# The second routing of a two-layer kernel: counts ahead of the shared expert's products, and two jobs handed from VectorE to ScalarE

## Chip, cores and metric

One core of a Trainium2 chip. The metric is the device time of one execution in microseconds (us), the median over several runs.

## What is computed

A tensor x of 8 batches of 512 tokens of width 128 (4096 tokens in all) goes through two layers. The first is attention plus a mixture of experts. The second is a state-space block plus a mixture of 16 gated experts, of which each token uses one. The change lies in the second mixture:

```python
x = hidden_states.reshape(-1, h)
logits = x @ w_router.T
_, top_idx = jax.lax.top_k(logits, TOP_K)              # TOP_K = 1, E = 16
mask = jax.nn.one_hot(top_idx, E, dtype=logits.dtype).sum(axis=1)
scores = jax.nn.sigmoid(logits) * mask
masked_inputs = scores.T[:, :, None] * x[None, :, :]
gate_up = jnp.einsum('eth,ehf->etf', masked_inputs, gate_up_proj)
gate, up = jnp.split(gate_up, 2, axis=-1)
expert_out = jnp.einsum('etf,efh->eth', up * jax.nn.silu(gate), down_proj)
shared = jax.nn.silu(x @ w_gate.T) * (x @ w_up.T) @ w_down.T
out = shared + expert_out.sum(axis=0)
```

## The kernel before

The kernel is a row of stages. Each is a block with one instruction stream per engine (TensorE, VectorE, ScalarE, GpSimd, called POOL in the profile, and SP, which issues DMAs). Engines synchronize by semaphores inside a block, and a barrier stands between blocks. Layer 1's stages are `norm_and_mix`, `route` (with tag "b" here), `expert_tiles`, `step_sizes` and `state_space`; `store_acc` ends the kernel. In the profile of before, `route` runs from about 853.6 us on and `expert_tiles` from 926.7 us on.

`route` is used by both layers; the second call passes a `SharedGated` object as `gated`. It does two jobs side by side.

The routing proper, on VectorE: with P = 128 tokens in partitions, NT = 32 tiles of tokens and E = 16 experts, it takes the largest logit of each token (kept in `bgate`), the first expert that has it (`pick`, copied to `chosen`), and casts the picks to bf16 (`picked`). TensorE counts them with two matmuls (`count()`: `p_rank`, ranks inside a tile; `p_total`, totals by expert and tile). VectorE copies the totals (L946), scans them (L947), and works out each token's row in the table of experts' inputs (L949 to L960, `slot`, in the trace `bslot_sb`). Every VectorE step of this chain increments the semaphore `chain` and waits for itself. L967 to L970 give each tile of the table its expert (`owner`). POOL fills constant tables first (L849 to L858), for which VectorE waits with `tables`.

The rows: every token's normed row `xn` (128 partitions x 32 tiles x 128) is multiplied by its score, Sigmoid of the largest logit, in place. In the kernel before this is `scale` on VectorE, one instruction for the first 4 tiles and one for the other 28, each followed by an increment of `scaled`. POOL scatters the rows into the table in HBM, one indirect DMA for each of the 32 tiles (`scatter_rows`, L51): the first 4 after `scaled` is 1, the other 28 after it is 2. It then waits for all to land. SP meanwhile loads the experts' weights.

The shared expert, `SharedGated`, in B = 8 batches of L = 512 tokens: `turn_weights` transposes its three weight matrices on TensorE, and VectorE keeps each from PSUM (`keep_weights`, L2250). For each batch `hidden` computes the gate and the up half on TensorE (the second batch's gate half waits for the first Silu, its up half for the first product), `act` applies Silu on ScalarE (L2237), `hide` multiplies the two on VectorE (L2264), `output` is the second product on TensorE, and `add_out` adds it to the accumulator (L2269). The order on each engine is written out by hand. On VectorE it is: weights, picks, `hide(0)`, cast, `hide(1)`, `add_out(0)`, totals, scan, slots, scaling, and then the other batches. On TensorE: weights, hidden(0), hidden(1), output(0), counts, hidden(2), and so on.

Of the kernel before, what the change touches and what calls it, by code (L numbers as in the profile page):

```python
# [7 lines left out]
ALU = mybir.AluOpType  # L8
# [766 lines left out]
def route(nc, R, tag, w, E, K, TILES, logits=None, shared=None, gated=None):  # L775
# [4 lines left out]
    with ExitStack() as own:  # L780
# [63 lines left out]
        @block.gpsimd  # L844
        def _(pool):
            exact = dict(allow_small_or_imprecise_dtypes=True)
            if logits is not None:
                nc.gpsimd.memset(R["zeros"][:], 0.0).then_inc(zeros_set, 1)
            nc.gpsimd.iota(e_no[:], [[0, NT], [1, E]], base=0, channel_multiplier=0, **exact).then_inc(tables, 1)  # L849
            nc.gpsimd.memset(ones[:], 1.0).then_inc(tables, 1)  # L850
            nc.gpsimd.memset(reset[:], 1.0).then_inc(tables, 1)
            pool.wait_ge(tables, 3)
            nc.gpsimd.memset(reset[:, :, 0], 0.0).then_inc(tables, 1)

            nc.gpsimd.affine_select(out=below[:], in_=ones[:], compare_op=ALU.is_gt, fill=0.0, base=0,
                                    pattern=[[1, P]], channel_multiplier=-1).then_inc(tables, 1)
            nc.gpsimd.iota(t_rows[:], [[0, E], [P, NT]], base=0, channel_multiplier=0, **exact).then_inc(tables, 1)
            nc.gpsimd.iota(tile_no, [[1, TILES], [0, E]], base=0, channel_multiplier=0, **exact).then_inc(tables, 1)  # L858
            if shared is not None:
                shared.pool(pool)  # L860
            if gated is not None:
                gated.scatter(pool)

        @block.tensor
        def _(pe):
            def count():
                pe.wait_ge(tables, 7)
                pe.wait_ge(picked_set, 1)
                nc.tensor.matmul(p_rank[:], below[:], picked[:], start=True, stop=True)
                nc.tensor.matmul(p_total[:], ones[:], picked[:], start=True, stop=True).then_inc(counted, 1)  # L870

            if gated is not None:
                gated.turn_weights(pe)

                gated.hidden(pe, 0, True)
                gated.hidden(pe, 1, False)
                gated.output(pe, 0, 0, True)
                count()
                gated.hidden(pe, 2, False)
                gated.output(pe, 1, 1, True)  # L880
                with pe.Fori(1, B // 2 - 1) as i:
                    for u in range(2):
                        gated.hidden(pe, i * 2 + u + 1, False)
                        gated.output(pe, i * 2 + u, u, False)
                gated.hidden(pe, B - 1, False)
                gated.output(pe, B - 2, 0, False)
                gated.output(pe, B - 1, 1, False)
            else:
                shared.turn_biases(pe)
                done = 0  # L890
                for b in range(B):

                    more = {2: EARLY_SCORES // 3, 3: EARLY_SCORES - EARLY_SCORES // 3, 6: 18, 7: 18}.get(b, 0)
                    shared.products(pe, b, b % 2, b == 0, scores=(done, done + more))
                    done += more
                    if b == 3:
                        count()
                shared.first_scores(pe, done, H * T)
                shared.biases(pe)

        @block.vector
        def _(dve):
            steps = Chain(dve, chain)

            def step(ins):
                steps.add(ins)
                steps.settle()
# [2 lines left out]
                return x.unsqueeze(2).to_broadcast([P, NT, E])  # L910

            tt, stt = nc.vector.tensor_tensor, nc.vector.scalar_tensor_tensor
            if gated is not None:
                gated.keep_weights(dve)
            if logits is not None:
                step(nc.vector.tensor_reduce(top[:, 0], logits, AX.X, ALU.max))
                tt(w, logits, by_row(top[:, 0]), ALU.subtract).then_inc(shifted, 1)
# [6 lines left out]
            for k in range(K):  # L924
                step(nc.vector.tensor_reduce(gate[:, k], values, AX.X, ALU.max))
                step(tt(is_max[:], values, by_row(gate[:, k]), ALU.is_equal))

                step(stt(out=key[:], in0=is_max[:], scalar=-2.0 * E, in1=e_no[:], op0=ALU.mult, op1=ALU.add))
                step(nc.vector.tensor_reduce(first_key[:], key[:], AX.X, ALU.min))
                step(tt(pick[:, k], key[:], by_row(first_key[:]), ALU.is_equal))  # L930
                if k < K - 1:

                    step(stt(out=left[:], in0=pick[:, k], scalar=-4.0, in1=values, op0=ALU.mult, op1=ALU.add))
                    values = left[:]
                step(nc.vector.tensor_copy(chosen[:], pick[:, 0]) if k == 0 else
                     tt(chosen[:], chosen[:], pick[:, k], ALU.add))
                if gated is not None:
                    gated.hide(dve, 0, 0, True)
            nc.vector.tensor_copy(picked[:], chosen[:].rearrange("p t e -> p e t")).then_inc(picked_set, 1)
            if shared is not None:  # L940
                shared.first_maxima(dve, 0, EARLY_SCORES)
            else:
                gated.hide(dve, 1, 1, True)
                gated.add_out(dve, 0, 0)
            dve.wait_ge(counted, 1)
            step(nc.vector.tensor_copy(total[:], p_total[:]))  # L946
            step(nc.vector.tensor_tensor_scan(run[:].rearrange("p e t -> p (e t)"), reset[:].rearrange("p e t -> p (e t)"),  # L947
                                              total[:].rearrange("p e t -> p (e t)"), 0.0, ALU.mult, ALU.add))
            step(tt(over[:], run[:, :, NT - 1:NT].to_broadcast([P, E, NT]), t_rows[:], ALU.is_gt))  # L949
            step(nc.vector.tensor_reduce(tiles[:], over[:], AX.X, ALU.add))  # L950
            step(nc.vector.tensor_tensor_scan(cum[:], ones[:, 0:E], tiles[:], 0.0, ALU.mult, ALU.add))
# [7 lines left out]
                step(nc.vector.tensor_reduce(slot_f[:, k], prod[:], AX.X, ALU.add))  # L959
            step(nc.vector.tensor_copy(slot[:], slot_f[:]))  # L960
            if gated is not None:
                gated.scale(dve)
                gated.hide(dve, 2, 0, False)
                gated.add_out(dve, 1, 1)
                gated.hide(dve, 3, 1, False)
                gated.add_out(dve, 2, 0)
# [1191 lines left out]
    sp.dma_start(raw[:, 2], A["w_down"].rearrange("d (c p) -> d c p", p=P)).then_inc(w_in, 16)  # L2158


class SharedGated:

    def __init__(self, nc, own, A, R):
        def sb(name, shape):
            return own.enter_context(nc.sbuf_tensor("v_" + name, shape, F32))

        def ps(name, shape):
            return own.enter_context(nc.psum_tensor("v_" + name, shape, F32))  # L2170

        self.nc, self.A, self.R, self.CF = nc, A, R, A["w_gate"].shape[0] // P
        CF = self.CF
        self.score = sb("score", [P, NT])
        self.raw = shared_raw(A, R)
        self.wT = sb("wT", [P, 3, CF, P])
        self.sil = sb("sil", [P, CF, L])
        self.hid = sb("hid", [P, 2, CF, L])
        self.p_h = ps("p_h", [P, 2, CF, L])
        self.p_o = ps("p_o", [P, 2, T, D])  # L2180
        self.p_w = self.p_o[:, 0].rearrange("p t d -> p (t d)")[:, 0:CF * P].rearrange("p (c q) -> p c q", c=CF)
        (self.w_turned, self.w_kept, self.gate_done, self.up_done, self.sil_done, self.hid_done, self.o_done,
         self.o_added, self.scored, self.scaled, self.scattered, self.loaded) = (
            nc.alloc_semaphore("v_" + n) for n in ("w_turned", "w_kept", "gate_done", "up_done", "sil_done", "hid_done", "o_done",
                                                   "o_added", "scored", "scaled", "scattered", "loaded"))
# [5 lines left out]
        loads = 1 + load_second(sp, self.R, "b", self.A["down"], self.loaded)  # L2191
        sp.wait_ge(self.loaded, 16 * loads)

    def scatter(self, pool):
        for n, tiles in enumerate((range(T), range(T, NT))):
            pool.wait_ge(self.scaled, n + 1)
            scatter_rows(self.nc, self.R, "b", self.R["bslot"], tiles, self.scattered)
# [31 lines left out]
    def act(self, act, best):  # L2229
# [3 lines left out]
        def batch(b, first):  # L2233
# [2 lines left out]
                act.wait_ge(self.hid_done, b)  # L2236
            nc.scalar.activation(self.sil[:], self.p_h[:, 0], ACT.Silu).then_inc(self.sil_done, 1)  # L2237

        batch(0, True)
        batch(1, False)  # L2240
        act.wait_ge(best, 1)
        nc.scalar.activation(self.score[:], R["bgate"][:, 0], ACT.Sigmoid).then_inc(self.scored, 1)
        batch(2, False)
        with act.Fori(3, B) as b:
            batch(b, False)

    def keep_weights(self, dve):
        for m in range(3):
            dve.wait_ge(self.w_turned, m + 1)
            self.nc.vector.tensor_copy(self.wT[:, m], self.p_w).then_inc(self.w_kept, 1)  # L2250

    def scale(self, dve):

        dve.wait_ge(self.scored, 1)
        for part in (slice(0, T), slice(T, NT)):
            xn, score = self.R["xn"][:, part], self.score[:, part]
            self.nc.vector.tensor_tensor(xn, xn, score.unsqueeze(2).to_broadcast(xn.shape), ALU.mult).then_inc(self.scaled, 1)

    def hide(self, dve, b, u, first):
        dve.wait_ge(self.up_done, b + 1)  # L2260
# [154 lines left out]
```

## Time and profile before

| | |
|---|---|
| median of 3 runs | 1546.57 us (1544.96 to 1547.42) |
| profiled execution, its own time | 1548.7 us |
| span of that execution | 1547.0 us, 22131 instructions |
| busy share of the span: TensorE, VectorE, ScalarE, POOL | 79%, 72%, 59%, 46% |
| mean granted TensorE clock | 0.928 of full speed |

The profile is of one execution. The shares are averages over stages that differ; what a change inside one stage is worth has to be read from that stage, from the waits that end last there. "Granted clock" is the share of TensorE's full speed that the chip allowed in a stretch.

### The profile page before, as it was taken

The page shows a single profiled execution, that of the slowest core. Times are in us where ns is not written, and L with a number is a line of the kernel's source. Part 1 is how long each engine was busy: PE and PEld are TensorE (multiplying, and loading weights), DVE is VectorE, ACT ScalarE, POOL GpSimd, SP SyncE. Part 2 cuts the span into 40 slices and gives each one's busy share as a digit, 9 for nine tenths or more (in the row PEclk, how much of TensorE's full clock was granted, in tenths as well). Part 3 has the DMA queues.
Part 4 walks back from the last instruction along what each step waited for, and adds up shares of the span by engine and source line. Part 5 has one row for each costly group of instructions (what it writes and reads, how often), then busy time and mean ns, then how long its engine had stood idle before and what let it go on. Part 6 is the DMA issues. An engine that isn't in the chain of part 4 may idle for free. (4 is left out here: it accounts for less than half of the span.)

```text
span 1547.0 us, 22131 instructions
## 1 busy us (share of the span) xinstructions
PE 1218.3 (79%) x6564; PEld 657.2 (42%) x6564; DVE 1120.3 (72%) x1812; ACT 908.4 (59%) x1481; POOL 712.9 (46%) x634
## 2 busy tenths in 40 slices
PE   4769868888299978885399759977688887888886
PEld 2435412222099912221154339944344443444443
DVE  7767778888255478885431626568799999999996
ACT  3533147777188867776033213477777777777773
POOL 3221076651000063760110360057789788878884
PEclk9789989999699999999599888989799999999999
DMA  3448012442234422421111513210000000000001
GB/s 117 157 142 264 22 43 88 136 130 68 54 106 131 117 75 60 101 61 19 49 49 50 173 46 88 72 43 28 1 1 1 1 1 1 0 0 0 1 0 55
DMA packets 133761, 98.68 MB, mean 64 GB/s; under 512 B 27503, under 2 KB 119873, under 8 KB 133665
## 3 DMA queue, kind: packets, MB, share of 16 engines
q1 hardware_dynamic: 125473, 80.73, 17.9%
q0 software_dynamic: 8192, 16.79, 3.6%
q8 instruction: 46, 0.75, 0.2%
q14 instruction: 50, 0.41, 0.1%
HBM read 48.76 MB, written 40.24 MB: 58 GB/s over the span
## 5 line engine op out<-in xcount | busy, mean ns | idle before, releaser
L2088 DVE TENSOR_TENSOR_SCAN y_h<-y_p_da,y_dbu 128x512 f32<-128x512 f32 x256 | 297.7, 1208 | 28.4 <-ACT y_p_da L2039 14.4
L677 ACT ACTIVATE pr<-p_r 128x1024 f32<-128x1024 f32 x256 | 259.9, 1023 | 95.9 <-PE p_r L588 92.8
L699 DVE TENSOR_REDUCE nmax_sb<-p_r 128x2 f32<-128x1024 f32 x224 | 263.5, 1219 | 34.9 <-PE p_r L565 32.7
L1953 PE MATMUL y_p_y<-y_hc,ident_sb 128*128 128x512 f32 x512 | 244.9, 601 | 12.1 <-DVE y_yz L2112 11.6
L1883 POOL TENSOR_TENSOR y_dbu<-y_du,y_bs 128x512 f32<-128x512 f32 x192 | 239.4, 1271 | 30.3 <-ACT y_bs L2006 23.2
L2039 ACT ACTIVATE y_p_da<-y_dl,A_neg_sb 128x512 f32<-128x512 f32 x256 | 173.2, 688 | 72.6 <-DVE y_h L2088 69.9
L61 POOL DMA_INDIRECT hold_sb<-a_answers,aslot_sb x96 | 91.0, 948 | 160.2 <-POOLq L1013 131.6
L598 PE MATMUL p_o<-pr,va 128*32 128x512 f32 x1024 | 138.1, 612 | 17.5 <-ACT pr L677 9.0
L1873 POOL TENSOR_TENSOR y_hc<-y_h,y_cs 128x512 f32<-128x512 f32 x96 | 126.7, 1341 | 49.5 <-ACT y_cs L2030 49.5
L1953 PEld LDWEIGHTS y_p_y<-y_hc,ident_sb 128*128 128x128 f32 x512 | 95.1, 193 | 90.6 <-issue 71.0
L565 PE MATMUL p_r<-ks_sb,qs_sb 48*128 48x512 bf16 x448 | 88.7, 392 | 34.2 <-ACT pr L677 26.1
L588 PE MATMUL p_r<-qs_sb,ks_sb 64*128 64x512 bf16 x512 | 99.3, 391 | 18.7 <-DVE nmax_sb L699 17.2
L51 POOL DMA_INDIRECT a_table<-hold_sb,aslot_sb x96 | 92.8, 966 | 28.9 <-issue 28.9
L2098 DVE TENSOR_TENSOR y_hc<-y_h,y_p_c 128x1024 f32<-128x1024 f32 x80 | 95.5, 1195 | 0.0
L588 PEld LDWEIGHTS p_r<-qs_sb,ks_sb 64*128 64x128 bf16 x512 | 23.9, 93 | 160.9 <-DVE nmax_sb L699 123.4
L1169 DVE COPY aw1t<-hold_sb 128x256 f32 x112 | 32.9, 294 | 76.2 <-PE ap_h L1091 49.5
L507 POOL TENSOR_TENSOR acc_sb<-acc_sb,att 128x512 f32<-128x512 f32 x8 | 10.2, 1272 | 149.7 <-DMA att<-heads_out 149.7
L1153 ACT ACTIVATE ahid<-ap_h,ab1t 128x128 f32<-128x128 f32 x224 | 67.2, 374 | 11.1 <-PE ap_h L1091 6.8
L1921 PE MATMUL y_p_b<-y_bs,y_duT 128*128 128x128 f32 x256 | 38.8, 297 | 41.0 <-ACT y_bs L2012 41.0
L1091 PE MATMUL ap_h<-axT,aw1t 128*128 128x128 f32 x448 | 69.8, 281 | 0.0
L1101 PE MATMUL ap_y<-aw2t,ahid 128*128 128x128 f32 x448 | 67.7, 275 | 0.0
L1091 PEld LDWEIGHTS ap_h<-axT,aw1t 128*128 128x128 f32 x448 | 60.8, 198 | 0.0
(288 smaller groups left out, 2275.4 us busy)
## 6 DMA issues: line engine op xcount, KB each, us to landing
a_table<-zeros_sb SPq DMA_DIRECT2D x1, 7168.0 KB, 32.9
axs<-a_table SPq DMA_DIRECT2D x28, 256.0 KB, 2.8
a_answers<-ay SPq DMA_DIRECT2D x28, 256.0 KB, 2.2
hold_sb<-in_L_ffn_gate_up_proj SPq DMA_DIRECT2D x1, 4096.0 KB, 13.7
q_parts<-qk_p SPq DMA_DIRECT2D x8, 384.0 KB, 2.6
k_parts<-qk_p SPq DMA_DIRECT2D x8, 384.0 KB, 3.3
qs_sb<-q_parts SPq DMA_DIRECT2D x32, 96.0 KB
ks_sb<-k_parts SPq DMA_DIRECT2D x32, 96.0 KB
```

Source lines behind the costliest of these rows:

```text
L51: nc.gpsimd.indirect_dma_start(out=R[tag + "table"], out_offset=bass.IndirectOffsetOnAxis(ap=slot[:, k, t:t + 1], axis=0), in_=R["xn"][:, ...
L588: last = nc.tensor.matmul(p_r[:, bank("st", p), y], k[:, t * P:(t + 1) * P], q, start=True, stop=True)
L598: last = nc.tensor.matmul(p_o[VW * y:VW * (y + 1)], va[:, u, t, y % 2 * HH + 2 * g + y // 2], pr[:, w % 2, y], start=t == 0, stop=t == T - ...
L677: nc.scalar.activation(pr[:, w % 2, 2 * x:2 * x + 2], p_r[:, bank("st", 2 * w + x)], ACT.Exp).then_inc(exp_done, 1)
L699: nc.vector.tensor_reduce(nmax[:, t, h:h + HQ + 1:HQ], p_r[:, bank("max", p)], AX.X, ALU.max, negate=True).then_inc(max_done, 1)
L1091: last = nc.tensor.matmul(p_h[n][:, c], w1[:, n, c * P:(c + 1) * P], xT[:, u % 2, n * P:(n + 1) * P], start=True, stop=True)
L1873: nc.gpsimd.tensor_tensor(hc[:, n % 4, c], h[:, n % 4, c], cs[:], ALU.mult).then_inc(hc_pool, 1)
L1883: nc.gpsimd.tensor_tensor(dbu[:, n % 2, c], du[:, u, c], bs[:, n % 2], ALU.mult).then_inc(dbu_done, 1)
L1953: nc.tensor.matmul(p_y[:, c], R["ident"][:], hc[:, n % 4, c], start=n == 0, stop=n == NS - 1).then_inc(y_sum, 1)
L2039: nc.scalar.activation(p_da[:, c], dl[:, u, c], ACT.Exp, scale=R["A_neg"][:, c, n:n + 1]).then_inc(da_done, 1)
L2088: nc.vector.tensor_tensor_scan(h[:, n % 4, c], p_da[:, c], dbu[:, n % 2, c], 0.0, ALU.mult, ALU.add).then_inc(h_done, 1)
L2098: nc.vector.tensor_tensor(hc[:, n % 4], h[:, n % 4], p_c[:, n % 2].unsqueeze(1).to_broadcast([P, NC, L]), ALU.mult).then_inc(hc_done, 1)
```

## The change

`turn_weights`' results are kept by ScalarE instead of VectorE. On VectorE the cast and the totals with their scan now come before `hide(1)`; the cast stands ahead of `hide(0)`. The first `add_out` comes after the slots. On TensorE the counts stand between the first and the second `hidden`. The Sigmoid stands behind ScalarE's first Silu, and ScalarE scales the rows, one instruction of 128x128 for each tile: 4 before the second Silu, 28 behind it. Its other batches are unrolled. POOL waits in addition for step 18 of the chain, the cast of the slots.

```diff
@@ route, POOL @@
-                gated.scatter(pool)
+                gated.scatter(pool, chain, gated.slot_at)
@@ route, TensorE @@
                 gated.hidden(pe, 0, True)
+                count()
                 gated.hidden(pe, 1, False)
                 gated.output(pe, 0, 0, True)
-                count()
                 gated.hidden(pe, 2, False)
@@ route, VectorE @@
-            if gated is not None:
-                gated.keep_weights(dve)
...
-                if gated is not None:
-                    gated.hide(dve, 0, 0, True)
             nc.vector.tensor_copy(picked[:], chosen[:].rearrange("p t e -> p e t")).then_inc(picked_set, 1)
...
             else:
-                gated.hide(dve, 1, 1, True)
-                gated.add_out(dve, 0, 0)
+                gated.hide(dve, 0, 0, True)
             dve.wait_ge(counted, 1)
...
+            if gated is not None:
+                gated.hide(dve, 1, 1, True)
             step(tt(over[:], run[:, :, NT - 1:NT].to_broadcast([P, E, NT]), t_rows[:], ALU.is_gt))
...
             if gated is not None:
-                gated.scale(dve)
+                assert steps.n == gated.slot_at
+            if gated is not None:
+                gated.add_out(dve, 0, 0)
                 gated.hide(dve, 2, 0, False)
                 gated.add_out(dve, 1, 1)
@@ SharedGated @@
-    def scatter(self, pool):
+    def scatter(self, pool, chain, slot_at):
+        pool.wait_ge(chain, slot_at)
         for n, tiles in enumerate((range(T), range(T, NT))):
...
+        for m in range(3):
+            act.wait_ge(self.w_turned, m + 1)
+            nc.scalar.activation(self.wT[:, m], self.p_w, ACT.Copy).then_inc(self.w_kept, 1)
         batch(0, True)
-        batch(1, False)
         act.wait_ge(best, 1)
         nc.scalar.activation(self.score[:], R["bgate"][:, 0], ACT.Sigmoid).then_inc(self.scored, 1)
-        batch(2, False)
-        with act.Fori(3, B) as b:
+        act.wait_ge(self.scored, 1)
+        self.scale(act, range(T))
+        batch(1, False)
+        self.scale(act, range(T, NT))
+        for b in range(2, B):
             batch(b, False)
...
+    def scale(self, act, tiles):
+
+        for t in tiles:
+            last = self.nc.scalar.activation(self.R["xn"][:, t], self.R["xn"][:, t], ACT.Copy, scale=self.score[:, t:t + 1])
+        last.then_inc(self.scaled, 1)
```

## Rows read from the trace of the kernel before

**Rows 1.** the waits from 853 to 931 us: total, times, longest (us)
```profile
POOL b_table L51 <- DVE xn_second L2257: 21.1, 1, 21.1
...
PE bp_x L1081 <- DMA bxs<-b_table: 18.7, 1, 18.7
```

**Rows 2.** timeline, POOL and SP, scatters: start, length (us), instruction
```profile
878.07 4.45 POOL L51 DMA_INDIRECT b_table<-xn_second,bslot_sb  x1 [21.13 <-DVE xn_second L2257]
882.82 0.97 POOL L51 DMA_INDIRECT b_table<-xn_second,bslot_sb  x1 [0.30 <-issue]
...
889.18 1.44 POOL L51 DMA_INDIRECT b_table<-xn_second,bslot_sb  x1 [0.30 <-issue]
...
921.43 0.97 POOL L51 DMA_INDIRECT b_table<-xn_second,bslot_sb  x1 [0.31 <-issue]
926.75 0.37 SPq L1056 DMA_DIRECT2D bxs<-b_table  x1
```

**Rows 3.** two stretches: engines busy, granted clock, DMA share, GB/s
```profile
874.00:876.00 2.00, 1.76 (x5) 0.45 (x3) 1.93 (x3) 0.00 (x0) 0.00 (x0) 1.00 0.00 0
...
911.60:929.60 18.00, 0.00 (x0) 0.00 (x0) 1.19 (x5) 0.00 (x0) 8.36 (x9) 0.55 0.20 62
```

**Rows 4.** scaling of the rows: count, ns min/median/max, starts
```profile
L2257 DVE TENSOR_TENSOR xn_second<-xn_second,v_score x2: 693/2288/3883, 877.1 to 877.7; 128x512 f32<-128x512 f32 x1, 128x3584 f32<-128x3584 f32 x1
```

**Rows 5.** the timeline of VectorE through the routing
```profile
856.28 0.42 DVE L2250 COPY v_wT<-v_p_o 128x256 f32<-128x256 f32 x1 [0.78 <-PE v_p_o L2206]
856.97 0.69 DVE L925 TENSOR_REDUCE bgate_sb<-logits_sb 128x32 f32<-128x512 f32 x1 [0.27 <-POOL btile_no L858]
...
860.59 0.43 DVE L935 COPY bchosen_sb<-bpick 128x512 f32<-128x512 f32 x1
863.27 1.22 DVE L2264 TENSOR_TENSOR v_hid<-v_sil,v_p_h 128x1024 f32<-128x1024 f32 x1 [2.25 <-PE v_p_h L2216]
...
866.64 1.22 DVE L2264 TENSOR_TENSOR v_hid<-v_sil,v_p_h 128x1024 f32<-128x1024 f32 x1 [1.65 <-PE v_p_h L2216]
...
869.03 0.68 DVE L946 COPY btotal<-bp_total 128x512 f32<-128x512 f32 x1
...
871.01 0.69 DVE L949 TENSOR_TENSOR bt_rows<-brun,bt_rows 128x512 f32<-128x512 f32 x1
...
876.87 0.18 DVE L960 CAST bslot_sb<-bslot_f 128x32 int32<-128x32 f32 x1
...
882.62 0.68 DVE L2269 TENSOR_TENSOR acc_sb<-acc_sb,v_p_o 128x512 f32<-128x512 f32 x1
...
888.84 0.95 DVE L967 TENSOR_TENSOR btile_no<-btile_no,bcum 128x768 f32<-128x768 f32 x1
```

**Rows 6.** ScalarE by form, the nearest copy from PSUM of 128x256
```profile
L1147 ACT ACTIVATE bsil<-bp_h 128x256 f32<-128x256 f32 x48 | 18.5, 385 | 35.5 <-PE bp_h L1091 34.6 <-DVE bhid L1181 1.0
```

**Rows 7.** the timeline of ScalarE, and four diagonal copies of a later stage
```profile
860.58 1.02 ACT L2237 ACTIVATE v_sil<-v_p_h 128x1024 f32<-128x1024 f32 x1 [7.21 <-PE v_p_h L2216]
...
865.97 1.28 ACT L2242 ACT_TABLE_LOAD   x1
867.26 0.23 ACT L2242 ACTIVATE v_score<-bgate_sb 128x32 f32<-128x32 f32 x1
...
1095.32 1.28 ACT L2012 ACTIVATE y_bs<-ident_sb,b_col_sb 128x128 f32<-128x128 f32 x4
```

**Rows 8.** the timeline of TensorE and its weight loads around the counts
```profile
864.54 0.38 PEld L2216 LDWEIGHTS v_p_h<-xnT_second,v_wT 128*128 128x128 f32 x2 [0.48 <-DVE v_hid L2264]
...
868.23 0.38 PE L869 MATMUL bp_rank<-bpicked,bbelow 128*128 128x512 bf16 x1
...
868.66 3.60 PE L2216 MATMUL v_p_h<-xnT_second,v_wT 128*128 128x512 f32 x8
```

**Rows 9.** the timeline of POOL, first scatter of the first layer
```profile
202.88 1.23 POOL L51 DMA_INDIRECT a_table<-hold_sb,aslot_sb  x1 [0.19 <-issue]
```

**Rows 10.** page: granted TensorE clock in 40 slices (tenths)
```profile
PEclk9789989999699999999599888989799999999999
```

More of the change, by code:

```diff
@@ L2158, in load_shared_gated @@
     sp.dma_start(raw[:, 2], A["w_down"].rearrange("d (c p) -> d c p", p=P)).then_inc(w_in, 16)
+SLOT_AT = 18
 class SharedGated:
@@ L2174, in __init__ @@
         self.score = sb("score", [P, NT])
+        self.slot_at = SLOT_AT
         self.raw = shared_raw(A, R)
@@ L2237, in batch @@
             nc.scalar.activation(self.sil[:], self.p_h[:, 0], ACT.Silu).then_inc(self.sil_done, 1)
+        for m in range(3):
+            act.wait_ge(self.w_turned, m + 1)
+            nc.scalar.activation(self.wT[:, m], self.p_w, ACT.Copy).then_inc(self.w_kept, 1)
         batch(0, True)
-        batch(1, False)
         act.wait_ge(best, 1)
         nc.scalar.activation(self.score[:], R["bgate"][:, 0], ACT.Sigmoid).then_inc(self.scored, 1)
-        batch(2, False)
-        with act.Fori(3, B) as b:
-            batch(b, False)
[L2247 to L2257, printed above, removed]
+        act.wait_ge(self.scored, 1)
[3 more added lines that the diff above has]
+        for b in range(2, B):
+            batch(b, False)
+    def scale(self, act, tiles):
+        for t in tiles:
+            last = self.nc.scalar.activation(self.R["xn"][:, t], self.R["xn"][:, t], ACT.Copy, scale=self.score[:, t:t + 1])
+        last.then_inc(self.scaled, 1)
     def hide(self, dve, b, u, first):
```

## The prediction

> **What bounds the kernel now.** The chain that ended last covers only the close of the last stage, so the stage of the change has to be read from its own waits. The stages of layer 1 follow each other across barriers: none starts before every engine has left the one before. I therefore first look for what ends this stage last, in the waits between 853 us (routing starts) and 931 us (the expert tiles run). Two long ones matter: TensorE waits 18.7 us for the first tiles loaded from the table, and POOL waits 21.1 us for the scaled rows before it can scatter any [rows 1]. The timeline of POOL and SP joins them [rows 2]: 32 scatters run from 878.07 to 922.40 (921.43 + 0.97), and SP issues the first tile load at 926.75. Two scatters are usually 1.27 us apart (0.97 long, 0.30 of issue). The tail of 4.35 us (last landing and barrier) does not depend on the routing. Meanwhile TensorE runs nothing from 911.6 to 929.6 [rows 3]: the shared expert ended 11 us before the scatters. So POOL's scatters set the end of the stage, and the end is worth exactly what their train starts earlier or runs shorter.
>
> Two things in that train are not scatter work. Its first scatter takes 4.45 us where the next takes 0.97 [rows 2]. VectorE was just then scaling the last 28 tiles of rows: the long one of its two scalings takes 3.88 us from 877.7 [rows 4], so it ends near 881.6, and the scatter ends 0.95 later, at 882.52. Smaller: the scatter at 889.18 takes 1.44, while VectorE combined two SBUF tiles from 888.84 to 889.79 [rows 2, 5]. I read both as POOL held back while VectorE reads two operands from SBUF. The price of the first is 4.45 - 0.97 = 3.48 us, that of the second 0.47.
>
> The rest is the path to the slots on VectorE [rows 5]: the picks start at 856.97, held by POOL's last table, and the last one (L935) ends at 861.02. Then come batch 0's gated product (863.27, waits for TensorE), the cast, batch 1's product (866.64), an addition, the copy of the totals at 869.03, and the prefix sums. The slots are cast at 876.87 and ready at 877.05.
>
> **The change, part by part.**
>
> Weights kept by ScalarE. Three copies of 0.42 us leave VectorE, the last over at 856.70 [rows 5]. ScalarE's nearest read of 128x256 from PSUM takes 0.385 us [rows 6]. The picks don't move, since POOL's table releases them at 856.97. TensorE's first product hangs on the third copy; I take it as unmoved. Bounds: 0.1 us gained (3 x 0.035) to 0.6 lost (0.62 each, as for 620 columns at the Silu's 1.02 for 1024 [rows 7]). ScalarE is otherwise idle until 860.58.
>
> Cast and counts ahead. The cast moves from behind the product to 861.02, inside VectorE's wait for TensorE: nothing. The two counting matmuls now stand between hidden(0) and hidden(1); they take 868.66 - 868.23 = 0.43 us [rows 8], up to 0.86 at half the clock. Behind them on TensorE is hidden(1). Its first half reads no result of VectorE; its second half was held by batch 0's product and started at 864.54 after a wait of 0.48 [rows 8], so most of the 0.43 disappears there. It starts about 0.2 us later, and batch 1's product can be read at 866.64 + 0.2 = 866.85. The counts are there by 863.7 to 864.2, before VectorE is through with batch 0's product (863.27 + 1.22 = 864.49).
>
> Totals and scan. They now follow that product at once: from the copy of the totals to the next step took 871.01 - 869.03 = 1.98 us, so 864.49 + 1.98 = 866.47. The copy no longer stands behind batch 1's product and the addition.
>
> Batch 1's product, moved behind the scan. It needs TensorE (866.85) and ScalarE's Silu of batch 1. ScalarE's order is now: Silu of batch 0, over at 861.60; table load 1.28, 862.90; Sigmoid 0.23, 863.15; a wait for its own result, some 0.1; four scaled copies. For these the nearest row is the same form in a later stage: four in 1.28 us, so 0.30 apart and 0.39 long [rows 7]. That makes 864.5. Then the table back, 1.28 (the code lets this Silu wait for VectorE's product, which is over at 864.49: no delay), 865.8; Silu 1.02, 866.8. Both inputs arrive at nearly one time. I allow 0.2 for ScalarE's own waits: the product starts at 867.1 and ends at 868.3.
>
> To the slots. From L949 to the end of the cast took 877.05 - 871.01 = 6.04 us: 868.35 + 6.04 = 874.4. The scaled rows of the first batch have been ready since 864.5, so POOL waits for the slots alone. Before, the scatter began 0.3 us after its releaser (the first scaling, 877.1 + 0.69 = 877.77, against 878.07) [rows 2, 4]. It now begins at 874.7, against 878.07: 3.4 us earlier. Taken with the bounds above (weights 0.6 later, ScalarE 0.5 later, or all slack kept) 2.3 to 3.6.
>
> Scaling off VectorE. The 3.88 us instruction is gone, and what VectorE runs next to the first scatters (an addition, a gated product) reads one operand from SBUF and one from PSUM; such an addition from 882.62 to 883.30 left the scatter at 882.82 at its 0.97 [rows 2, 5]. Gain 3.48 us. Against it: the first scatter of layer 0 took 1.23 us [rows 9], 0.27 more than the others. I take half, 0.1. The 0.47 at the later scatter stays, its instructions being unchanged.
>
> Does the second part of the scaling arrive in time? ScalarE starts it after the Silu at 866.9: 28 x 0.30 = 8.4, done at 875.3. The fifth scatter needs it at 874.7 + 4 x 1.27 = 879.8. It is covered by 4.5 us; without that cover a late ScalarE would hold the train one for one. Behind the 28 copies stands Silu of batch 2 (876.3), for which TensorE's hidden(3) and VectorE wait. That product was at 881.5 before, now it is near 876.5, so the shared expert ends about 5 us earlier, near 906, and stays hidden behind a train that ends near 915.6. SP's weight loads for the tiles are through by 874 (DMA share 0.00 in the stretch after it [rows 3]), before the first scatter at 874.7.
>
> Here a page of the Trainium skill speaks against me. SBUF — State Buffer, section "Who interferes with whom", has an elementwise operation of two tensors, both in SBUF, delay GpSimd's reads, but not the making of DMA descriptors (marked there as inferred). By that rule the 3.48 us would have another cause and the gain would be 3.4, not 6.8. The trace disagrees: the 4.45 us scatter ends 0.95 us after VectorE's.
>
> **Sum.** 3.4 + 3.5 - 0.1 = 6.8 us; I take 6.6, leaning a little to the late side of ScalarE. The profiled execution, 1548.7 us with a span of 1547.0, would become 1542.1 and 1540.4. It lay 2.1 us above the median of the runs, 1546.57; against that median the forecast is 1540.0.
>
> **The rivals.**
>
> (a) The long first scatter was not VectorE's doing (first use, something in the queue). For it: layer 0's first scatter is also longer, by 0.27; against it: 0.27 is not 3.48. Then 3.4 us remain: 1543.2. The rule of the Trainium skill above (SBUF — State Buffer) would give the same.
>
> (b) The gain is given back behind the stage. TensorE's idle stretch before the tiles (911.6 to 929.6, mean clock 0.55) keeps its length, both of its ends moving by 5 to 7 us, so the tiles should start as cold. But the granted clock varies over the last third of the run [rows 10], and a phase that falls otherwise could cost 3 to 4 us: about 1543.5.
>
> (c) ScalarE's scaled copies are slow and the train starves at its fifth scatter: slower than before. The place is the second wait for scaled rows. The price is 28 d - 12.9 us, with d the distance of two copies, less the 6.8 gained; it decides from d = 0.70 us, and at 0.85 the result is 1546.6 + 4.1 = 1550.7. Against it: 0.30 in the nearest row, and the cover of 4.5 us.
>
> (d) The change doesn't advance the slots, because batch 1's product, now waiting in the middle of the chain for Silu, starts as late as the old chain did (ScalarE late by 3 us or more). Then 3.5 us from the scaling remain: 1543.1. Both table loads are in the sum already, and a third costs only 1.3.
>
> **How the numbers follow.** A measurement of this kernel can't tell less than 0.2% (3.1 us) from no change. Forecast, gain 5 to 8.3 us, 1538.3 to 1541.6: 0.78. (a) and (d), near 1543.2, together 0.10, split about evenly by the 3.1 us. (b) 0.09, a third of it still faster. (c) 0.03. That gives faster 0.86, same 0.11, slower 0.03. The range goes from 1538.2 to 1543.3, which takes in (a) and leaves out (c) and about half of (b).
>
> **What would show it.** First scatter at 874.4 to 875.8 and 0.97 to 1.25 us long; (a) if it is still over 3. L946 at 864.5, batch 1's product near 867.1, the slots near 874.4; (d) if that product starts after 869. ScalarE's row copies 0.30 apart, and no gap in front of the fifth scatter; (c) if there is one. Shared expert over near 906. First tile load at 919.9 to 920.5, and from there to the end of the span the same 620.3 us (1547.0 - 926.75) as before, within 1.5; (b) if it is longer. The prediction is wrong above all if POOL's pace isn't 1.27 us any more, or if the stretch behind the stage changes by more than the stage does.

## The result and the profile after

The changed kernel takes 1537.1 us (1535.85 to 1539.14, 3 runs) against 1546.57: ratio 0.9942, 95% interval 0.992 to 0.9965. With more runs of each kernel the ratio was 0.9936 (0.9923 to 0.9948), 9.9 us of 1547.33. The profiled span is 1534.1 us against 1547.0.

Three points split those 12.9 us: the stage's first POOL instruction (853.65 before, 852.14 after), SP's first tile load (926.75 and 916.94), and the end. Ahead of the stage, where nothing was changed, 1.5 us are gone; in the stage 73.10 - 64.80 = 8.3; behind it 620.25 - 617.16 = 3.1.

The waits of the stage, as [rows 1]: TensorE's wait for the tiles is as long as it was, POOL's for the rows 4.6 us shorter. The profile puts POOL's wait down to a scaled copy on ScalarE, the last of the 28, which ended at 871.83. The first scatter needs only the first four, done by 860.76, and the slots, ready at 871.60 (871.42 + 0.18); it starts 0.29 behind the slots, so the slots are what it waited for.

```profile
PE bp_x L1080 <- DMA bxs<-b_table: 18.9, 1, 18.9
...
POOL b_table L51 <- ACT xn_second L2259: 16.5, 1, 16.5
```

POOL and SP, as [rows 2]. The first scatter begins 19.75 us after the stage's start (before 24.42) and takes 1.07 us instead of 4.45. The distance of 1.27 and the tail of 5.33 us from the last scatter's start to SP's load are unchanged. The train from first start to last takes 39.72 us, before 43.36.

```profile
871.89 1.07 POOL L51 DMA_INDIRECT b_table<-xn_second,bslot_sb  x1 [16.47 <-ACT xn_second L2259]
873.27 0.97 POOL L51 DMA_INDIRECT b_table<-xn_second,bslot_sb  x1 [0.30 <-issue]
...
879.63 1.17 POOL L51 DMA_INDIRECT b_table<-xn_second,bslot_sb  x1 [0.30 <-issue]
...
911.61 0.97 POOL L51 DMA_INDIRECT b_table<-xn_second,bslot_sb  x1 [0.31 <-issue]
916.94 6.34 SPq L1055 DMA_DIRECT2D bxs<-b_table  x5
```

VectorE, as [rows 5]. The picks hang on the table as before and nothing stops the chain until batch 1's product at 864.40, which waits 1.28 us.

```profile
855.46 0.69 DVE L923 TENSOR_REDUCE bgate_sb<-logits_sb 128x32 f32<-128x512 f32 x1 [12.66 <-POOL btile_no L858]
...
859.54 0.59 DVE L935 CAST bpicked<-bchosen_sb 128x512 bf16<-128x512 f32 x1
860.05 1.22 DVE L2267 TENSOR_TENSOR v_hid<-v_sil,v_p_h 128x1024 f32<-128x1024 f32 x1
861.18 0.69 DVE L941 COPY btotal<-bp_total 128x512 f32<-128x512 f32 x1
861.90 1.22 DVE L942 TENSOR_TENSOR_SCAN brun<-breset,btotal 128x512 f32<-128x512 f32 x1
864.40 1.22 DVE L2267 TENSOR_TENSOR v_hid<-v_sil,v_p_h 128x1024 f32<-128x1024 f32 x1 [1.28 <-PE v_p_h L2220]
865.54 0.68 DVE L946 TENSOR_TENSOR bt_rows<-brun,bt_rows 128x512 f32<-128x512 f32 x1
...
871.42 0.18 DVE L957 CAST bslot_sb<-bslot_f 128x32 int32<-128x32 f32 x1
...
879.01 0.95 DVE L966 TENSOR_TENSOR btile_no<-btile_no,bcum 128x768 f32<-128x768 f32 x1
880.00 0.95 DVE L967 TENSOR_REDUCE bowner_f<-btile_no 128x48 f32<-128x768 f32 x1
```

ScalarE, as [rows 7]: the last weight copy, the table load, the four scaled copies, the load back, Silu of batch 1, the 28 others (8.28 us, so 0.30 apart) and Silu of batch 2.

```profile
854.43 0.38 ACT L2245 ACTIVATE v_wT<-v_p_o 128x256 f32<-128x256 f32 x1 [0.53 <-PE v_p_o L2210]
...
857.93 1.28 ACT L2248 ACT_TABLE_LOAD   x1
...
859.48 1.28 ACT L2259 ACTIVATE xn_second<-xn_second,v_score 128x128 f32<-128x128 f32 x4
861.34 1.28 ACT L2241 ACT_TABLE_LOAD   x1 [0.58 <-DVE v_hid L2267]
862.63 1.02 ACT L2241 ACTIVATE v_sil<-v_p_h 128x1024 f32<-128x1024 f32 x1
863.55 8.28 ACT L2259 ACTIVATE xn_second<-xn_second,v_score 128x128 f32<-128x128 f32 x28
871.73 1.01 ACT L2241 ACTIVATE v_sil<-v_p_h 128x1024 f32<-128x1024 f32 x1
```

TensorE: hidden(0) in one piece of 3.70 us, then 1.72 us without work, then the counts, released by the cast.

```profile
854.86 3.70 PE L2220 MATMUL v_p_h<-xnT_second,v_wT 128*128 128x512 f32 x8 [0.47 <-ACT v_wT L2245]
860.28 0.38 PE L869 MATMUL bp_rank<-bpicked,bbelow 128*128 128x512 bf16 x1 [1.72 <-DVE bpicked L935]
```

That is the first surprise. The mean granted clock over hidden(0) (one row per stretch: its length, busy time and instructions of TensorE, its weight loads, VectorE, ScalarE and POOL, then the clock, DMA share, GB/s) was 0.58 in the kernel before, most of it at the lower of the two levels, and 1.00 in the changed kernel:

```profile
857.00:863.20 6.20, 6.20 (x9) 2.62 (x10) 3.84 (x6) 1.02 (x1) 0.00 (x0) 0.58 1.01 384
```

```profile
855.00:858.50 3.50, 3.50 (x8) 1.30 (x8) 2.90 (x5) 1.60 (x2) 0.42 (x1) 1.00 1.03 400
```

The second surprise lies some 450 us later, in the state-space stage. In the kernel before ScalarE once stood still for 2.07 us with nothing to wait for but its own next instruction ("issue"), and VectorE's scan waited 2.40 us for it:

```profile
1306.11 0.60 ACT L2024 ACTIVATE y_duT<-y_p_s 128x512 f32<-128x512 f32 x1 [1.11 <-PE y_p_s L1935]
1308.78 1.30 ACT L2039 ACTIVATE y_p_da<-y_dl,A_neg_sb 128x512 f32<-128x512 f32 x2 [2.07 <-issue]
1309.50 2.34 DVE L2088 TENSOR_TENSOR_SCAN y_h<-y_p_da,y_dbu 128x512 f32<-128x512 f32 x2 [2.40 <-ACT y_p_da L2039]
```

The changed kernel's trace has no such wait of ScalarE. Nor does it load instructions there. Of the DMA queues from 1300 to 1400 us (packets, MB, share), first the kernel before, then the changed one, whose whole DMA traffic in that stretch is nothing:

```profile
q14 instruction: 6, 0.05, 0.2%
```

```profile
DMA packets 0, 0.00 MB, mean 0 GB/s; under 512 B 0, under 2 KB 0, under 8 KB 0
```

One of the six packets falls inside ScalarE's wait of the kernel before (1306.71 to 1308.78):

```profile
q14 instruction: 1, 0.01, 1.3%
```

### The profile page after: what moved, and what is told of

It reads as the page before. It is cut to its first block and busy times, and to the rows that moved or that the text cites. A ratio compares the mean times of both kernels' runs of the same rounds, so it can differ in the third digit from the quotient of the medians.

```text
span 1534.1 us, 22146 instructions
## 1 busy us (share of the span) xinstructions
PE 1220.0 (80%) x6564; PEld 658.8 (43%) x6564; DVE 1111.1 (72%) x1807; ACT 919.2 (60%) x1516; POOL 708.8 (46%) x634
## 5 line engine op out<-in xcount | busy, mean ns | idle before, releaser
L1944 PE MATMUL y_p_c<-hold_sb 96*128 96x512 bf16 (+1 forms) x128 | 50.5, 394 | 13.7 <-DVE y_hc L2097 13.7
```

## Experiments

Each ran beside the kernel before on the same chip. In the table, "load" is the first tile load after the stage's first POOL instruction, "behind" the span from that load to the end, "fetch" ScalarE's longest wait for its own next instruction in the state-space stage, and "clock" the level at hidden(0), all from one profile each. Comments in the diffs are notes to the reader.

| kernel | ratio, 95% interval | load, us | behind, us | fetch, us | clock |
|---|---|---|---|---|---|
| before (first profile) | | 73.10 | 620.3 | 2.1 | half |
| before again | 0.9999 (0.9989 to 1.0008) | 73.18 | 621.3 | 2.1 | half |
| weights alone | 0.9998 (0.9987 to 1.0009) | 70.33 | 622.9 | 2.3 | full |
| scaling alone | 0.9945 (0.9932 to 0.9959) | 68.75 | 618.1 | none | half |
| change, scaling back | 0.9977 (0.9967 to 0.9987) | 68.68 | 622.3 | 2.2 | full |
| change, weights back | 0.9930 (0.9917 to 0.9942) | 64.78 | 617.1 | none | full |
| change (first profile) | 0.9942 (0.9920 to 0.9965) | 64.80 | 617.2 | none | full |
| change again | 0.9936 (0.9923 to 0.9948) | 64.83 | 620.0 | none | mixed |
| change, held 8.5 us | 0.9994 (0.9984 to 1.0004) | 73.30 | 620.2 | none | full |
| before, 32 copies | 0.9978 (0.9969 to 0.9987) | 73.16 | 616.8 | none | half |
| before, 8 copies | 1.0006 (0.9997 to 1.0015) | 70.43 | 622.2 | 2.1 | full |
| change, 32 copies | 0.9955 (0.9941 to 0.9969) | 66.38 | 620.9 | 2.1 | half |
| before, TensorE busy | 1.0002 (0.9993 to 1.0012) | 70.67 | 622.8 | 2.1 | full |
| further ahead | 0.9918 (0.9904 to 0.9933) | 63.70 | 620.4 | none | half |

**The kernel before, again.** No edit.

> The kernel before, unchanged, as a second look. Ratio to before 1.000 within 0.2%. Theory A (the clock in the first product of the shared expert is a matter of the execution, not of the kernel): a second profile may show hidden(0) at the full clock, and then the first gated product on VectorE waits less and the scatters begin at 21.8 to 24.4 us after the stage's first POOL instruction. Theory B (ScalarE's faster handover of the weights keeps the clock up): hidden(0) again at half the clock, 6.4 us, and the first scatter again 24.4 us after the stage's start (878.07 - 853.65).

Again half the clock and 73.2 us, which looked like theory B, until the next runs.

**The changed kernel, again.** No edit.

> The changed kernel, unchanged, in more rounds. Of the 12.9 us by which its first profiled span was shorter, 8.3 lie in the stage, 1.5 before it and 3.1 behind it. If only the stage counts, the ratio is 1 - 8.3/1546.6 = 0.9946; if the forecast of 6.6 was right and the rest chance, 0.9957; if what lies behind the stage is systematic too, 0.9926 or less. Theory A: the first scatter begins 19.7 to 21.5 us after the stage's start, varying with the clock. Theory B: again 19.75.

The interval holds 8.3 us and also 10; it can't tell them apart. The stage was 64.83 us again, at a mixed clock. But the stretch behind it took 620.0 us, not 617.2: one profile of this kernel can be 2.8 us from another there.

**Weights alone.**

```diff
 (kernel before)
-                gated.keep_weights(dve)
+        for m in range(3):      # in act
+            act.wait_ge(self.w_turned, m + 1)
+            nc.scalar.activation(self.wT[:, m], self.p_w, ACT.Copy).then_inc(self.w_kept, 1)
```

> The kernel before with the three weight copies moved to ScalarE alone. Forecast's own term: nothing, ratio 1.000, first scatter 24.4 us after the stage's start. Theory B: hidden(0) takes 3.7 us instead of 6.4, the picks end before it, and VectorE's waits of 2.25 and 1.65 us shrink: first scatter about 2 us earlier, ratio 0.9987. Theory A: either of the two, by chance.

The time did not move (0.9998), the forecast's own term. The clock at hidden(0) was full this time and the load 2.8 us earlier, but what lies behind took 2.6 us more than in the first profile of before.

**The change with the weights back on VectorE.** The same lines, the other way.

> The changed kernel with the three weight copies given back to VectorE. Forecast's own term: ratio to before as for the changed kernel. Theory B: hidden(0) takes 6.4 us again, the product of batch 0 waits for it, first scatter 21 us after the stage's start instead of 19.75, ratio about 0.0008 higher than the changed kernel's. Theory A: no difference beyond chance.

Full clock with VectorE's copies: theory B falls. No effect of the handover of the weights on the clock or the time shows (0.9930, within the changed kernel's interval).

**Scaling alone.**

```diff
 (kernel before; POOL also waits for chain step 18)
-                gated.scale(dve)
+        act.wait_ge(self.scored, 1)      # behind the Sigmoid
+        self.scale_by_act(act, range(T))
+        self.scale_by_act(act, range(T, NT))
```

> The kernel before with the scaling alone moved to ScalarE, all 32 copies behind its Sigmoid. Lock theory (VectorE's two-operand scaling held the first scatter): first scatter 0.97 to 1.1 us long, begins as before within 0.5 us of the slots, train 43.4 - 3.4 = 40.0 us, first tile load 3.4 to 4.1 us earlier, ratio 0.9976. Rival (a) of the forecast, which is also what the page's rule gives: the first scatter stays over 3 us, ratio 0.9995 to 1.000.

```profile
876.10 1.07 POOL L51 DMA_INDIRECT b_table<-xn_second,bslot_sb  x1 [20.30 <-DVE bslot_sb L961]
```

The first scatter took 1.07 us and the load came 4.35 us earlier at the same half clock, a little more than the 3.4 to 4.1 of the lock theory. But the time fell by 8.5 us (0.9945), twice as much. This miss showed that something outside the stage takes part.

**The change with the scaling back on VectorE**, behind the slots.

```diff
-        act.wait_ge(self.scored, 1)
-        self.scale(act, range(T))
         batch(1, False)
-        self.scale(act, range(T, NT))
...
+                dve.wait_ge(gated.scored, 1)     # on VectorE, behind the slots
+                for part in (slice(0, T), slice(T, NT)):
+                    xn, score = R["xn"][:, part], gated.score[:, part]
+                    nc.vector.tensor_tensor(xn, xn, score.unsqueeze(2).to_broadcast(xn.shape), ALU.mult).then_inc(gated.scaled, 1)
```

> The changed kernel with the scaling given back to VectorE behind the slots. Order term alone: slots 19.5 to 21.3 us after the stage's start, train 43.4 us, first tile load 4 us earlier than before. If stage gains add up, the ratio is 1 - 4/1547 = 0.9974, and its difference from the changed kernel 3.6 us. If the gain behind the stage hangs on the whole shift, the ratio is 0.996 or less.

POOL's first scatter, and the two scalings on VectorE, merged in one row:

```profile
874.51 3.90 POOL L51 DMA_INDIRECT b_table<-xn_second,bslot_sb  x1 [17.73 <-DVE xn_second L963]
872.98 4.49 DVE L963 TENSOR_TENSOR xn_second<-xn_second,v_score 128x512 f32<-128x512 f32 x2
```

The scalings end at 877.47 and the scatter at 878.41, 0.94 later, the same distance as before (0.95), though the scatter began at another point of the scaling. The load was 4.4 us earlier than in the first profile of before, and 1.7 to 2.0 us earlier than in its profiles at full clock, which this one has as well. The time fell by 3.6 us, as expected if stage gains add up. ScalarE's wait is there again (2.2 us), although the weights on ScalarE and the unrolled batches are as in the changed kernel: only the 32 scaled copies are missing. Of the scaling's 6.3 us (0.9977 - 0.9936) the stage shows 3.9.

**The change, held.** POOL fills a dead table 15 times ahead of the scatters (8.5 us later start).

```diff
+                pool.wait_ge(chain, gated.slot_at)
+                pool.wait_ge(gated.scaled, 1)
+                for n in range(15):
+                    nc.gpsimd.memset(e_no[:], 0.0).then_inc(tables, 1)
+                    pool.wait_ge(tables, 8 + n)
                 gated.scatter(pool, chain, gated.slot_at)
```

> The changed kernel with 15 fills of a dead table on POOL ahead of its scatters, some 8.3 us in all, so that the stage is as long as before the change. If everything that was gained is the stage, the ratio is 1.000 within 0.001 (0.9936 + 8.3/1547 = 0.999). If a part of the measured 9.9 us arises elsewhere or by chance of the kernel's code, it stays 0.998 or less.

0.9994: most of the gain goes with the stage. By the recorded sum this is the branch in which everything gained is the stage. That is at odds with the account below, by which some 3.4 us should have stayed (0.9978), outside this interval (0.9984 to 1.0004). The two meet only if the stage of before is taken at the full clock (70.3 to 70.7 us), since the hold (73.30, at full clock) is then 2.6 to 3.0 us too long; but no other run shows that the clock in this stage moves the total. This point stays open.

The ten profiles so far (with that of "further ahead", described last) then gave a rule that the next runs tested: the fetch wait was in all four that scale on VectorE and in none of the six that scale on ScalarE.

**The kernel before with 32 copies**, of one column each, in ScalarE's idle time in the routing stage.

```diff
         batch(2, False)
+        for j in range(32):
+            last = nc.scalar.activation(R["b_col"][:, j:j + 1], R["bgate"][:, 0, 0:1], ACT.Copy)
```

> The kernel before plus 32 copies of one column into a buffer that nothing reads before it is overwritten, on ScalarE, in its 11 us of idle time inside the routing stage. Work and waits of the stage are unchanged. Fetch theory: the four profiles of kernels that scale on VectorE show ScalarE standing 2.1 to 2.3 us for nothing but its own next instruction in the state-space loop (and instruction packets from 1300 to 1400 us), the six that scale on ScalarE show neither; what makes the difference is where the 32 extra instructions put the loop in ScalarE's stream. Then this kernel loses the wait too: stage as before (73.1 us or 70.3), state-space stage about 3 us shorter, ratio 0.998. Rival (the state-space stage profits in some way from the scaling being off VectorE or from chance): the wait is still there, ratio 1.000.

```profile
870.10 3.08 ACT L2245 ACTIVATE b_col_sb<-bgate_sb 128x1 f32<-128x1 f32 x32
...
q14 instruction: 1, 0.01, 0.0%
```

Stage unchanged (73.16, scatter at 24.40, 4.45 us long), no wait in the state-space stage, one instruction packet instead of six from 1300 to 1400 us, and 0.9978. Adding 3.08 us of useless work to ScalarE made the kernel 3.4 us faster.

**With 8 copies.** The same with `range(8)`.

> The same with 8 copies instead of 32. Fetch theory: the wait depends on the place of the loop, so it may go, stay or change; if it stays, the time is that of before (ratio 1.000), if it goes, 0.998. The rival expects 1.000 and the wait as before.

The wait stayed (2.1 us, six packets) and so did the time. The theory had left all three outcomes open, so this run tests only that wait and time go together.

**The changed kernel with 32 copies.** The same, behind its Silu of batch 2.

> The changed kernel plus 32 such copies. Fetch theory: stage as in the changed kernel (64.8 us); the wait may come back, since the loop moves again by as much; then the ratio is 0.9936 + 0.0022 = 0.996, otherwise 0.993 to 0.994. In both cases time and wait go together. Rival: ratio 0.993 to 0.994 whatever the profile shows of the wait.

VectorE's product of batch 0 at half the clock, the first scatter, and ScalarE in the state-space loop:

```profile
861.69 1.22 DVE L2270 TENSOR_TENSOR v_hid<-v_sil,v_p_h 128x1024 f32<-128x1024 f32 x1 [1.41 <-PE v_p_h L2220]
...
873.10 1.07 POOL L51 DMA_INDIRECT b_table<-xn_second,bslot_sb  x1 [17.53 <-DVE bslot_sb L957]
...
1300.85 1.30 ACT L2038 ACTIVATE y_p_da<-y_dl,A_neg_sb 128x512 f32<-128x512 f32 x2 [2.15 <-issue]
```

The wait came back (with three instruction packets from 1300 to 1400 us), and 0.9955 is what was expected with it. Its interval (0.9941 to 0.9969) overlaps the changed kernel's (0.9923 to 0.9948), so by time alone the loss isn't proven. This is the changed kernel without the gain from the instruction stream: 7.0 us. It is also the one profile of it with hidden(0) wholly at half the clock, the case that the forecast had worked out.

**The kernel before with TensorE kept busy** in its waits for the weights.

```diff
         for m in range(3):
             if m > 0:
+                for _ in range(3):
+                    self.nc.tensor.transpose(self.p_h[:, 1, 1, 0:P], self.R["ident"][:], self.R["ident"][:])
                 pe.wait_ge(self.w_kept, m)
 (and again ahead of the last wait)
```

> The kernel before plus 9 transposes of the identity on TensorE, 3 in each wait for a kept weight matrix, into a part of PSUM that the first product overwrites. Clock theory (the forecast took hidden(0) at half the clock, 6.4 us, where the changed kernel's profile has it at the full clock, 3.7 us): with TensorE busier in front of it the clock stays up, VectorE's waits for batch 0's and batch 1's products shrink and the scatters begin 22.1 instead of 24.4 us after the stage's start; ratio 0.9985. If the clock there is set by what came earlier, hidden(0) stays at half the clock in some executions, the transposes delay it by up to 0.6 us, ratio 1.000.

```profile
857.19 5.42 PE L2220 MATMUL v_p_h<-xnT_second,v_wT 128*128 128x512 f32 x12 [0.19 <-DVE v_wT L2254]
```

The row takes in hidden(0) and four products more, 0.45 us each, so the clock was full (8 in 3.70 us in the first profile after). Scatter at 22.1 us, load 2.4 us earlier, and no gain in time (1.0002). One profile can't show whether the transposes kept the clock up; what the full clock gave in this stage doesn't show in the total.

**Further ahead.** The picks wait for the first constant table only, and batch 1's product stands behind the slots.

```diff
-            dve.wait_ge(tables, 7)
+            dve.wait_ge(tables, 1 if gated is not None else 7)
             values = w
...
+            dve.wait_ge(tables, 7)           # ahead of the totals
             dve.wait_ge(counted, 1)
...
-            if gated is not None:
-                gated.hide(dve, 1, 1, True)
             step(tt(over[:], ...
...
+                gated.hide(dve, 1, 1, True)      # behind the slots
                 gated.add_out(dve, 0, 0)
```

> The changed kernel with two more steps: the picks wait for the first constant table only instead of all seven (2.5 us earlier), and the product of batch 1 stands behind the slots (a wait of 1.3 and 1.1 us of work leave the chain). The counts then wait for hidden(0) at about 6.6 us after the stage's start at full clock (9.6 at half). Slots near 15.2 (full) or 17.5 (half), scatters begin at 15.5 to 17.8, the ratio is 0.9936 - 3/1547 = 0.9915 to 0.992. ScalarE's second part of the scaling starts after the Silu of batch 1, near 11, and is over at 20: in time for the fifth scatter at 20.6 only narrowly; if it is late, the train has one gap.

```profile
853.13 0.69 DVE L923 TENSOR_REDUCE bgate_sb<-logits_sb 128x32 f32<-128x512 f32 x1 [10.09 <-POOL be_no L849]
...
861.81 1.22 DVE L2267 TENSOR_TENSOR v_hid<-v_sil,v_p_h 128x1024 f32<-128x1024 f32 x1 [3.89 <-PE v_p_h L2220]
...
870.78 0.18 DVE L956 CAST bslot_sb<-bslot_f 128x32 int32<-128x32 f32 x1
871.25 1.07 POOL L51 DMA_INDIRECT b_table<-xn_second,bslot_sb  x1 [15.59 <-DVE bslot_sb L956]
```

Picks 2.6 us earlier in the stage, but batch 0's product then waits 3.89 us for TensorE at half the clock. The slots are ready at 18.58 us after the stage's start, 1.1 later than expected at half the clock, and the scatters begin at 18.87; no gap at the fifth. 0.9918 is the best ratio of all; its interval overlaps the changed kernel's (0.9923 to 0.9948), so only its lead over the kernel before is shown.

## Why the prediction was wrong

Its direction was right and its size too small: 6.6 us against 9.9, with 1537.1 below the range.

The step that failed is the last of its list: from the first tile load to the end "the same 620.3 us (1547.0 - 926.75) as before, within 1.5". The first profile of the changed kernel had 617.2, the second 620.0, so no single profile shows the size of the miss; the experiments do. The forecast looked behind the stage for the clock alone (b), and only for a loss. What it missed is ScalarE's instruction stream. The 32 scaled copies are 32 more instructions ahead of the state-space loop, and with them ScalarE no longer waits for its next instruction inside it. The batches that the change unrolls and the three weight copies don't do this: the change with the scaling back has both, and the wait. 32 idle copies took 3.4 us off the kernel before (0.9978, interval 0.9969 to 0.9987), where they touch nothing else. The same copies put 2.9 us on the changed kernel (0.9955 - 0.9936, overlapping intervals). 8 copies did nothing. This part of the gain comes not from what the 32 scaled copies compute but from how many instructions they are.

The traces give the size of the wait's effect. Count VectorE's 256 scans (L2088 in the kernel before) in the state-space stage: from the start of the 121st to that of the 129th it took 14.9 to 15.3 us in the seven profiles with the wait, and 12.7 in six of the seven without. So the wait itself delays the chain by 2.2 to 2.6 us, which the interval of the 3.4 allows. The one exception, "further ahead", took 14.2 without a wait of ScalarE: TensorE's granted clock was 0.74 there from 1289 to 1293 us, 1.00 in the changed kernel, and the same eight products took 2.07 us instead of 1.15. First "further ahead", then the changed kernel:

```profile
1291.14 2.07 PE L1920 MATMUL y_p_b<-y_bs,y_duT 128*128 128x128 f32 x8 [2.18 <-ACT y_bs L2011]
```

```profile
1291.18 1.15 PE L1920 MATMUL y_p_b<-y_bs,y_duT 128*128 128x128 f32 x8 [2.18 <-ACT y_bs L2011]
```

The whole stretch behind the load took 620.3 to 622.9 us in the seven profiles with the wait (mean 621.8) and 616.8 to 620.4 in the seven without (mean 618.5). These 3.3 us are more than the 2.2 to 2.6. Other steps of 1.3 to 1.7 us, such as the one shown, stand at other scans in both groups; whether the wait makes them more frequent isn't shown.

A rule of the Trainium skill stands behind it: Runtime: NRT & Kernel Launch, section "Instruction fetch mechanics", has each engine keep a window of two pages of instructions and says that a taken branch to a page outside of it stalls until that page is fetched. The rows agree in kind: the wait is inside a loop, in the same pass in all seven profiles, an instruction packet falls inside it, and from 1300 to 1400 us these profiles have 6 such packets (3 in the change with 32 copies) where those without it have 0 or 1. No run here measured the size of a page, nor which branch it is; that the place of the loop in the stream decides is the reading that fits, not a thing measured.

What is left is the stage, and the forecast's sum for it holds. It was made at half the clock in hidden(0). In the profile that has this (the change with 32 copies) batch 1's product starts 13.33 us after the stage's start (forecast 867.1 - 853.65 = 13.45) and the first scatter at 20.82 (forecast 21.05). The load comes at 66.38, 73.10 - 66.38 = 6.7 earlier; the sum said 6.8. By time that kernel gains 7.0 (0.9955), and 9.9 less 3.4 leaves 6.5. Only "held" (0.9994) doesn't fit this split, as said there. Term by term:

- Weights on ScalarE, nothing: held, as far as 0.9998 (0.9987 to 1.0009) can tell. Copies of 0.38 us.
- Counts ahead, batch 0's product at 863.27, unmoved in its waiting for TensorE: held at half the clock (9.41 us after the stage's start in the change with 32 copies, 9.62 before). In the first profile after it began at 7.91, behind the cast, since TensorE ran at full clock. That is why this profile's first scatter is 4.67 us earlier and not 3.4. Profiles at full clock exist of the kernel before too (weights alone, 8 copies, TensorE busy): their loads come at 70.3 to 70.7 us, and against them the change gains 5.5 to 5.9. The 8.3 us between the first two profiles compare a half-clock execution with a full-clock one.
- The order Silu, load, Sigmoid, four copies, load, Silu: 861.34 for the load back and 863.65 for the end of Silu of batch 1, ahead of the product at 864.40. ScalarE was not what the product waited for; TensorE was. Slots to the end of the cast 871.60 - 865.54 = 6.06 us, forecast 6.04.
- Scaling off VectorE, 3.48 less 0.1: held. The train is 3.64 shorter, of which 3.38 is the first scatter (4.45 to 1.07; forecast 0.97 to 1.25) and 0.27 the later one (1.44 to 1.17), which fell differently against VectorE's L966. Rival (a) is refuted: 1.07 us in all seven profiles with the scaling on ScalarE, 4.45 and 3.90 with it on VectorE, and both long ones end 0.94 to 0.95 us after VectorE. These rows also go against the inference of the Trainium skill (SBUF — State Buffer, "Who interferes with whom") that two SBUF operands leave the making of descriptors alone. The scatters also have the tile of the slots (`bslot_sb`) as an input; whether its reading or the making of descriptors was held, no run separates. The reduction L967, one operand, did not hold the scatter that was then running: it ended at 880.80, 0.84 us after L966.
- The cover: 28 copies done at 871.83, the fifth scatter at 877.08, so 5.2 us to spare, forecast 4.5; rival (c) is out by a wide margin (0.30, not 0.70).
- Shared expert over at 901.76, 49.6 us after the stage's start (forecast near 906, 52.4), while the train ends at 912.58: hidden, as said.

One more point stays open. At hidden(0) the clock was at half in six of the fourteen profiles and at full in seven, in kernels of either kind. The two kinds of execution differ in the stage by 2.4 to 2.8 us, but less in the total: from the stage's first instruction to the end of the span, before and its variants with the fetch wait took 693.3 and 694.5 us at half and 692.6 to 693.5 at full. In the stretch behind, the full-clock executions took 1 to 2.6 us more. The traces place this in the first 100 scans of the state-space stage: 168.1 us in before, before again and before with 32 copies (half clock), 170.8 to 170.9 in weights alone, 8 copies and TensorE busy (full clock). It isn't tied to the clock at hidden(0), though: "weights back" had full clock there and 168.4, "scaling alone" half and 171.3. What decides it isn't shown.

## What to carry to other kernels

Read a stage's gain from its own start to the next stage's first instruction, and check the clock in both profiles before the difference is believed: here 8.3 us between two single profiles stood for 6.5 to 7.0. A stretch that nothing changed can differ by 2.8 us between two profiles of one kernel, so take its size from runs side by side. Move an elementwise operation with two SBUF operands away from the moment at which POOL issues an indirect DMA. When an edit changes an engine's number of instructions ahead of a loop, look in the loop for waits on nothing but "issue", and test with idle instructions before the gain or loss is credited to the edit.

## What the runs showed of the hardware

- ScalarE waited 2.1 to 2.3 us for its next instruction in one pass of a loop, or not at all, depending on how many instructions stood ahead of the loop. It delayed VectorE's scans by 2.2 to 2.6 us; removing it in the kernel before gave 3.4 us of the total (2.0 to 4.8 by the interval).
- An indirect DMA on POOL that starts while VectorE multiplies two operands from SBUF ends 0.94 to 0.95 us after VectorE, whether it began 0.4 us into the operation (4.45 us) or 0.9 us (3.90 us). Without such an operation it took 0.97 to 1.07.
- The same products took 3.70 us at the full granted clock and 6.4 at half in executions of one and the same kind of kernel, and the total hardly showed it.
